# Reading the slots' logits from PSUM in the exponentials, with ScalarE's copies behind them

### What does this kernel compute?

```python
xn, sn = rmsnorm(x, norm_gamma), rmsnorm(slot_embeds, slot_norm_gamma)
logits = einsum('bnd,esd->bnes', xn, sn)
dispatch = softmax(logits, axis=1)                        # over the tokens, for each slot
combine = softmax(logits.reshape(b, n, e * s), axis=-1)   # over all slots, for each token
slots = einsum('bnd,bnes->besd', xn, dispatch)
h = gelu(slots @ w1 + b1)
eo = h @ w2 + b2
out = einsum('bmd,bnm->bnd', eo, combine)
```

### What was edited?

The exponentials and maxima of the four units read the logits in PSUM; the exponential's scale is the root, and VectorE multiplies the maximum by it in one more small step. ScalarE's copies come behind the exponentials, the block `kp3` behind the second slot product, and VectorE's order changes to match.

```diff
         def unit_scores(u):
-            k = 2 * (u - U_SLOT)
-            return comb[:, k:k + 2, :] if u < U_HEAD1 else halves(bank(S0 + u % 2))
+            return logit_bank(u - U_SLOT) if u < U_HEAD1 else halves(bank(S0 + u % 2))
...
             for q in range(2):
-                last = nc.scalar.activation(ex[:, u % 4, q, :], unit_scores(u)[:, q, :], ACT.Exp,
+                e = 2 * (u - U_SLOT) + q
+                scale = slot_norm.root[:, 0, e:e + 1] if u < U_HEAD1 else 1.0
+                last = nc.scalar.activation(ex[:, u % 4, q, :], unit_scores(u)[:, q, :], ACT.Exp, scale=scale,
                                             bias=neg_max[:, u % 4, q:q + 1], accum_out=row_sum[:, u % 4, q:q + 1])
...
         def dve_unit_max(dve, u):
+            dve.wait_ge(scores_ready, u + 1)
+            at_least(dve, exp_ready, u - 3)
+            biggest = nc.vector.tensor_reduce(neg_max[:, u % 4, :], unit_scores(u), AX.X, ALU.max, negate=True)
             if u < U_HEAD1:
-                dve.wait_ge(logit_copied, u - U_SLOT + 1)
+                e = 2 * (u - U_SLOT)
+                biggest.then_inc(slot_max, 1)
+                dve.wait_ge(slot_max, u - U_SLOT + 1)
+                dve.wait_ge(slot_norm.step, SLOT_STEPS)
+                nc.vector.tensor_tensor(neg_max[:, u % 4, :], neg_max[:, u % 4, :], slot_norm.root[:, 0, e:e + 2],
+                                        ALU.mult).then_inc(max_ready, 1)
             else:
-                dve.wait_ge(scores_ready, u + 1)
-            at_least(dve, exp_ready, u - 3)
-            nc.vector.tensor_reduce(neg_max[:, u % 4, :], unit_scores(u), AX.X, ALU.max,
-                                    negate=True).then_inc(max_ready, 1)
+                biggest.then_inc(max_ready, 1)
...
             pe_unit_transposes(pe, U_SLOT)
-            pe_kp(pe, 3, (0,))
             pe_unit_transposes(pe, U_SLOT + 1)
             pe_slot_product(pe, 0)
             pe_unit_transposes(pe, U_SLOT + 2)
             pe_slot_product(pe, 1)
+            pe_kp(pe, 3, (0,))
             pe_token_max(pe)
             pe_kp(pe, 3, (1,))
             pe_token_spread(pe)
...
+            act_unit_exp(act, U_SLOT)
             logit_copy(0)
+            act_unit_exp(act, U_SLOT + 1)
+            act_unit_hi(act, U_SLOT)
             logit_copy(1)
-            act_unit_exp(act, U_SLOT)
-            logit_copy(2)
-            act_unit_exp(act, U_SLOT + 1)
-            logit_copy(3)
-            act_unit_hi(act, U_SLOT)
             act_unit_exp(act, U_SLOT + 2)
             act_unit_hi(act, U_SLOT + 1)
+            logit_copy(2)
             act_unit_exp(act, U_SLOT + 3)
+            logit_copy(3)
             act_slots(act, 0)
...
             dve_unit_inv(dve, U_SLOT + 1)
+            dve_unit_lo(dve, U_SLOT)
+            dve_unit_max(dve, U_SLOT + 3)
+            dve.wait_ge(logit_copied, 2)
             largest(comb_a[:, :, :], comb[:, 0:2, :], comb[:, 2:4, :])
-            dve_unit_max(dve, U_SLOT + 3)
-            dve_unit_lo(dve, U_SLOT)
             dve_unit_inv(dve, U_SLOT + 2)
+            dve_unit_lo(dve, U_SLOT + 1)
+            dve.wait_ge(logit_copied, 4)
             largest(comb_b[:, :, :], comb[:, 4:6, :], comb[:, 6:8, :])
-            dve_unit_lo(dve, U_SLOT + 1)
             dve.wait_ge(comb_max, 2)
             largest(comb_a[:, :, :], comb_a[:, :, :], comb_b[:, :, :])
             dve_unit_inv(dve, U_SLOT + 3)
```

More of the change, by code:

```diff
@@ L302, in xattn_ffn_kernel @@
         xc_made, xr_made, xr_hi_made, xr_lo_made = sem("xc_made"), sem("xr_made"), sem("xr_hi_made"), sem("xr_lo_made")
-        comb_max, spread_copied = sem("comb_max"), sem("spread_copied")
+        comb_max, slot_max, spread_copied = sem("comb_max"), sem("slot_max"), sem("spread_copied")
         logit_copied, comb_step, token_T = sem("logit_copied"), sem("comb_step"), sem("token_T")
```

### What does the profiler show before the change?

One profiled execution on the slowest core, in us unless ns is written; L12 is line 12 of the kernel. 1 busy time (PEld: TensorE's weight loads), 2 busy tenths in 40 slices (PEclk: granted clock), 3 DMA queues, 4 the chain that ended last, 5 costly groups with the idle time before them and its releaser, 6 DMA issues.

```text
span 205.1 us, 3841 instructions; the slowest of 8 cores (202.8 to 205.1 us)
## 1 busy us (share of the span) xinstructions
PE 184.2 (90%) x1340; PEld 169.0 (82%) x1340; DVE 150.2 (73%) x302; ACT 131.4 (64%) x313; POOL 80.5 (39%) x80
## 2 busy tenths in 40 slices
PE   7679899898898999999899999999778798999983
PEld 7578789787687899999899999864667798998973
DVE  5335876899865877899987866967587959664683
ACT  4344655571168779973876776885558989855081
POOL 6375500096223600066333023663926467740100
PEclk9979999999999999999999999999999999999999
DMA  6899999103291005959699999999910000000001
GB/s 143 191 284 238 297 428 315 38 3 26 78 289 70 0 0 173 286 192 256 205 240 275 319 290 251 343 224 256 249 40 2 0 5 0 0 3 0 0 3 51
DMA packets 9668, 31.10 MB, mean 152 GB/s; under 512 B 1090, under 2 KB 5714, under 8 KB 6898
## 3 DMA queue, kind: packets, MB, share of 16 engines
q1 hardware_dynamic: 6578, 26.93, 43.7%
q0 software_dynamic: 2560, 3.15, 11.8%
q10 hardware_dynamic: 512, 0.79, 1.4%
HBM read 26.38 MB, written 0.26 MB: 130 GB/s over the span
## 4 chain that ended last, share of the span: by engine, by line
PE 55%; DVE 15%; DMA 9%; ACT 8%; issue 7%; SPq 2%; POOL 1%; DVEq 0%; ACTq 0%
PE bank L477 26%; PE bank L792 9%; DMA k_low<-k 6%; DMA ring<-in_rows 4%; DVE xn L1281 3%; PE bank L889 3%; PE bank L591 3%; ACT ex L388 3%; PE bank L377 3%; PE bank L498 2%; DVE prob_lo L412 2%; DVE x L1274 2%; PE bank L624 2%; PE bank L810 2%; PE bank L722 2%
## 5 line engine op out<-in xcount | busy, mean ns | idle before, releaser
L477 PE MATMUL bank<-slots_sb,ring 128*128 128x128 f32 x256 | 30.0, 275 | 0.0
L424 POOL TENSOR_TENSOR ex<-ex,row_inv 128x512 f32<-128x512 f32 x20 | 21.7, 1085 | 20.0 <-DVE row_inv L409 20.0
L477 PEld LDWEIGHTS bank<-slots_sb,ring 128*128 128x128 f32 x256 | 29.3, 192 | 0.0
L792 PE MATMUL bank<-w_s,h_s 128*128 128x256 f32 x192 | 24.9, 286 | 1.0 <-issue 1.0
L792 PEld LDWEIGHTS bank<-w_s,h_s 128*128 128x128 f32 x192 | 23.5, 191 | 1.3 <-issue 1.3
L415 POOL TENSOR_TENSOR eo_s<-eo_raw,eo_s 128x256 fp32r<-128x256 f32 x7 | 8.3, 1184 | 41.0 <-ACT eo_s L1130 41.0
L1119 ACT ACTIVATE ex<-bank,small_sb 128x128 f32<-128x128 f32 x64 | 18.0, 384 | 4.6 <-PE bank L477 4.5
L412 DVE TENSOR_TENSOR w_s<-ring,w_s 128x1024 fp32r<-128x1024 f32 x16 | 19.5, 1217 | 0.2 <-ACT w_s L1065 0.2
L388 ACT ACTIVATE ex<-bank,neg_max 128x256 f32<-128x256 f32 x32 | 14.9, 474 | 5.5 <-DVE neg_max L403 5.2
L1065 ACT ACTIVATE w_s<-ring 128x1024 fp32r<-128x1024 f32 x16 | 17.0, 1074 | 2.2 <-PE bank L792 1.9
L591 PE MATMUL bank<-ex,v_pad 128*128 128x256 f32 x64 | 16.2, 380 | 0.4 <-DVE xT L1283 0.4
(11 more groups left out here) (217 smaller groups left out, 491.3 us busy)
## 6 DMA issues: line engine op xcount, KB each, us to landing
ring<-in_w SPq DMA_DIRECT2D x16, 1024.0 KB, 11.9
k_both<-k POOLq DMA_DIRECT2D x8, 256.0 KB, 8.5
k_low<-k SPq DMA_DIRECT2D x8, 256.0 KB, 8.4
kv_raw<-in_w_kv SPq DMA_DIRECT2D x2, 768.0 KB, 13.5
sT_raw<-in_slotsT SPq DMA_DIRECT2D x1, 1024.0 KB, 8.0
slot_raw<-in_slots SPq DMA_DIRECT2D x1, 1024.0 KB, 16.8
b_sb<-in_b POOLq DMA_DIRECT2D x8, 128.0 KB, 8.4
ring<-in_w_q SPq DMA_DIRECT2D x1, 1024.0 KB, 16.0
```

What stands on the lines that cost most here:

```text
L424: nc.gpsimd.tensor_tensor(ex[:, u % 4, :, :], ex[:, u % 4, :, :], row_inv[:, u % 4, :].unsqueeze(2).to_broadcast([P, 2, N]), ALU.mult).the ...
L477: last = nc.tensor.matmul(dst, l, r, start=i == 0, stop=i == len(prods) - 1)
L792: last = nc.tensor.matmul(bank(O0 + e % 2)[:, 0:D], l, r, start=hc == 0 and i == 0, stop=hc == HT - 1 and i == 2)
```

### How long did it take before?

| | |
|---|---|
| time, median of 3 runs | 206.0 us (205.97 to 207.16) |
| the profiled execution | 206.94 us; span of its slowest core (core 1) 205.1 us |
| spans of the 8 cores | 202.8 to 205.1 us |
| granted TensorE clock, core 1 | 0.992 |
| busy share of TensorE, VectorE, ScalarE, GpSimd | 90%, 73%, 64%, 39% |
| high part of one unit (`prob_hi`), ScalarE | 0.60 us |
| maximum over a 128x512 tile, VectorE | 0.69 us |
| normalising of a unit of the dispatch, GpSimd | 1.04 to 1.41 us |
| the last three `largest` steps, VectorE | 0.67, 0.73, 0.42 us |
| first exponential starts, ScalarE | 63.02 us |
| last logit product ends, TensorE | 65.1 us |
| TensorE busy in 62 to 66, 66 to 70, 70 to 74 us | 3.56, 3.42, 4.00 us |
| TensorE busy in 100 to 128 us | 28.00 us |

### What happened to the run time?

Run time went up by 0.89%.

| | before | after |
|---|---|---|
| time, median | 205.99 us (4 runs, 205.73 to 207.16) | 208.2 us (4 runs, 207.46 to 209.32) |
| ratio to before | | 1.0089, 95% interval 1.0054 to 1.0124 |
| profiled execution | 206.94 us, span 205.1 us (core 1) | 208.6 us, span 206.8 us (core 0) |
| core spans | 202.8 to 205.1 us | 203.7 to 206.8 us |

The account below looks back on a forecast made before the run. TensorE was taken to set the pace from about 70 us on. Expert 0 starting 1.6 us late gave 206.0 + 1.6 = 207.6, less some slack: 207.5 us forecast, between 206.2 and 208.7.

Parts of the forecast that it names:

- The last copy ends near 71.0, the transposes start 1.4 us later.: ScalarE's last copy was to end near 71.0 instead of 66.54, delaying VectorE's last maxima and the tokens' transposes to 73.1.
- ScalarE's wait for the first unit's transposes: On ScalarE after exponential 1, a stall of 1.2 us was forecast, from 64.6 until the transposes at 65.8.
- its work behind that wait: On ScalarE behind the stall, two splits, three copies and two exponentials were to take about 5.2 us.
- The first exponential starts at 61.9 instead of 63.02, and the gain stops at TensorE.: TensorE's logit products run to 65.1, so the first transposes were to come 0.4 us earlier, not 1.1.
- The prediction's sum: Transposes 1.4 us later plus 0.2 for the low part: expert 0 starts 1.6 us late, near 75.2.
- the alternative that was called the strongest: Last maxima hide behind TensorE's products and its idle 1.0 us is won: 205.1 us; no chance of its own given.
- The third unit's low part puts another 0.2 before the column maximum.: On VectorE, this low part (0.69 us), now behind the last maxima, was to delay the column maximum by 0.2 us.
- A shift of that start should reach the end nearly whole: From expert 0's hidden products (73.62) TensorE runs almost without gaps, so their shift should reach the kernel's end nearly whole.

### Why was the prediction right in size and incomplete in its reasons?

**The main cause, outright.** The measure used here is the time on TensorE from its first logit product to the first hidden product of expert 0; the change raised it from 14.56 to 15.99 us. The change puts two pieces of work late, and both come due just ahead of the tokens' transposes on TensorE (those for each token's largest logit). One is the wait for the last copies of the logits: the token maxima need them, and with only that wait removed from the changed kernel the measure fell from 15.99 to 15.27 us, and the ratio to before from 1.0089 to 1.0013 (0.9986 to 1.0040). The other is the first part of the `kp3` block, keys of the next attention. Its PSUM bank holds the last unit's logits, which the fourth exponential now reads, so it had to leave the early place, in a wait of TensorE, for a late one among products; moved alone in the kernel before, it raised the measure from 14.56 to 15.41 us and the time by 0.75%. The two overlap: in the changed kernel the block (0.87 us) fills part of the 1.54 us between the end of the second slot product (12.42 us after the first logit product) and the tokens' transposes (13.96). That is why removing the wait alone gave back only half, and why a kernel with both gone is back at 14.41 us and a ratio of 0.9984. With the block moved behind the transposes in the changed kernel they started no sooner (13.95), since they then waited for the maxima alone.

**The forecast, 207.5 us (206.2 to 208.7), most likely within 1%.** The median came to 208.2 us, slower by 0.89% (0.54 to 1.24). The stretch from the first logit product to the first hidden product grew by 1.43 us; 1.6 had been forecast for it.

**"The last copy ends near 71.0, the transposes start 1.4 us later."** This held: against the first logit product the last copy ended at 12.01 us (11.94 forecast), and the transposes came 1.36 us later than before. Two parts were off, and it is luck that they offset each other: ScalarE's wait for the first unit's transposes ended 0.2 us sooner than forecast, and its work behind that wait took 5.47 us (66.31 to 71.78), not 5.2. The wait itself was 0.81 us, not 1.2; the rest of that difference is that the exponentials ahead of it were slower. A pair took 1.09 us (62.48 to 63.57), not 0.98. They have one more operand that is a column of values, the root. From the view of the tile `ex`, ScalarE's exponentials of the kernel after (times in ns, min/median/max):

```profile
L389 ACT ACTIVATE ex<-bank,neg_max x32: 464/474/500, 151.4 to 182.5; 128x256 f32<-128x256 f32 x32
L389 ACT ACTIVATE ex<-bank,neg_max,slot_norm_root x8: 557/580/620, 62.5 to 70.3; 128x256 f32<-128x256 f32 x8
```

Same line, same shape, both from PSUM: 580 ns with the root, 474 without. The Trainium skill, "ScalarE: Activation LUTs", section "What ACT_TABLE_LOAD costs", puts each [128,1] pointer operand at about 93 ns; the difference here, 106 ns, is near that.

**"The first exponential starts at 61.9 instead of 63.02, and the gain stops at TensorE."** Against the first logit product it starts at 2.71 us instead of 3.96, 1.25 earlier. The first transposes gained 0.6 us (5.90 instead of 6.50; 0.4 was forecast), and the third unit's 0.16; the second slot product ended 0.18 earlier. ScalarE is where the gain went: it waited for the first transposes, then had a high part and a copy to do, and so its third exponential started 7.75 us after the first logit product instead of 7.83. That hardly any of the gain would be left was judged rightly.

**The step that failed: what stands on TensorE between the second slot product and the transposes.** The prediction's sum spoke of the maxima alone and had no term for the block, whose move is in the diff. That the sum came out near all the same is luck: of the two paths the longer decides, and in the changed kernel the maxima were done 13.90 us after the first logit product, the block at 13.29. The gap shows in the alternative that was called the strongest: if the maxima hid behind TensorE's products, the 1.0 us in which TensorE stood idle before would be won and the kernel would take 205.1 us. With the maxima taken off the wait the measure was still 15.27 us, 0.7 above the kernel before, because the block had taken their place. Nor was the idle time to be won: with both causes gone only 0.15 us were, for TensorE still waited 0.60 and 0.91 us for GpSimd to normalise the second and the third unit.

**"The third unit's low part puts another 0.2 before the column maximum."** Missed: from the tokens' transposes to the hidden product it took 2.03 us after and 1.96 before. The spread waited for the second part of the block (74.00 to 74.87) and not for VectorE's maximum (done at 74.62).

**"A shift of that start should reach the end nearly whole"** (of the transposes and the hidden products behind them). It did: behind the first hidden product the cores take 130.2 us on average, against 130.5 before.

**The remaining distance.** The ratio gives 1.8 us, the stretch 1.43. The interval of the ratio (1.1 to 2.6 us) covers the difference, and no run isolates it. For the same reason 0.7 us can be read from the traces but hardly from the ratios: another kernel with a measure of 15.27 us, the changed one with ScalarE's second copy moved ahead of the first unit's high part, had a ratio of 1.0046 where the one without the wait had 1.0013.

### What carries over to other kernels?

Reading a result from PSUM sooner starts its consumer sooner, but it also holds the bank longer: look for the work that waits for that bank, and count its full length if it moves from an idle stretch into a busy one. When copies are put behind more urgent work on the same engine, find the last reader of the last copy; it sees the whole queue. Where the chain of waits names one late input, ask what the engine would do if that input were early: here a block of 0.87 us lay right beneath it, and taking away the named input alone gave back only half.

### What did the runs show of the hardware?

**Half clock early in the run, on some cores.** In the profiled execution of the kernel after, five cores have a mean granted clock of 0.990 to 0.992 and spans of 205.7 to 206.8 us, three have 1.000 and 203.7 to 203.8 us. On those five TensorE falls to the lower of its two levels (1.2 GHz) near 12 or 13 us. Two cores of that execution by stretches (us, busy us of each engine, granted clock, DMA share, GB/s):

```profile
core 0: us, PE busy (x) PEld busy (x) DVE busy (x) ACT busy (x) POOL busy (x), PEclk, DMA share, GB/s
...
10.00:12.00 2.00, 0.13 (x1) 0.16 (x1) 0.69 (x2) 1.93 (x6) 1.91 (x2) 0.90 0.96 287
12.00:14.00 2.00, 2.00 (x8) 1.91 (x9) 0.16 (x1) 0.66 (x2) 2.00 (x1) 0.50 0.60 188
14.00:16.00 2.00, 2.00 (x11) 1.60 (x10) 1.07 (x2) 0.50 (x2) 0.78 (x3) 0.75 0.24 88
```

```profile
core 5: us, PE busy (x) PEld busy (x) DVE busy (x) ACT busy (x) POOL busy (x), PEclk, DMA share, GB/s
...
10.00:12.00 2.00, 0.52 (x4) 0.55 (x5) 0.85 (x2) 1.75 (x5) 1.94 (x2) 1.00 0.97 324
12.00:14.00 2.00, 2.00 (x16) 1.89 (x14) 0.88 (x2) 0.97 (x2) 1.94 (x2) 1.00 0.95 234
14.00:16.00 2.00, 1.69 (x10) 1.15 (x8) 0.24 (x1) 0.69 (x1) 0.54 (x3) 1.00 1.13 332
```

Core 0's TensorE was nearly idle from 10 to 12 us (0.13 of 2) and then got through 8 matmuls in 2 us where core 5 did 16. By core 0's granted clock (0.90, 0.50, 0.75) up to 1.7 us of full speed were lost, an estimate from these rows; its first logit product starts at 59.77 us, core 5's at 57.97: 1.8 us, as much as the change is worth. The Trainium skill, "TensorE: Matmul & The Clock Gate", section "What's actually happening", says that the throttle is the default and activity releases it; that the clock of core 0 rose again between 14 and 16 us, with TensorE busy without a break since 12, fits this. Which cores fall stays open. It happened in the kernel before too, so it is not an effect of the change, and there core 1, busy for 0.50 of the 2 us from 10 to 12, was granted 0.64 and then 0.50 in the next two stretches, while core 0, busy for only 0.14, kept 1.00. Since the slowest core sets the time, two executions can differ by more than the change does, and a landmark inside the trace (here the first logit product) made differences of 0.7 us readable.

**GpSimd beside VectorE.** GpSimd normalises a unit in 1.04, 1.20 or 1.41 us. In the runs shown it takes 1.41 when a VectorE step of 0.67 us with two SBUF inputs started 0.16 us before it (67.83 and 67.99 in the changed kernel with all copies ahead of the third exponential; two of the four units before the change), 1.20 when such a step of 0.42 us started 0.12 us before it (the fourth unit, 73.25 and 73.37 after the change), and 1.04 beside steps with an input in PSUM. The VectorE step had 0.51 or 0.30 us left, and GpSimd took 0.37 or 0.16 us longer: in both cases 0.14 less than what was left. The other way round the delay falls on VectorE: in the changed kernel with the maxima taken off the last copies a step that started at 68.76, while GpSimd worked until 69.13, took 0.91 us instead of 0.67 to 0.69. The Trainium skill, "SBUF — State Buffer", section "SBUF: two separate sides", describes one port pair shared by the two engines, held by whoever starts first while the other waits; the direction of both delays fits that, though no run here isolates it, nor the 0.14 us.
